# A fused graph, attention and expert layer: when the early expert results are added to the output, and how edge groups and early tiles are paired

### What does this kernel compute?

```python
xn = layernorm(x)
x = x + gnn(xn, W_rel, src, dst, edge_type, edge_weight) + mix(xn)
# gnn:  out[dst] += edge_weight * (xn[src] @ W_rel[edge_type])
# mix:  linear attention, two layer norms and a 256-256 MLP
xf = layernorm(x)
w, i = top_k(xf @ Wg + bg, 2); w = softmax(w)
for e in range(8):
    out += w_dense[:, e] * (gelu(xf @ W1[e] + b1[e]) @ W2[e] + b2[e])   # 256 -> 1024 -> 256
x = x + out
```

### Which lines change?

The edge groups 58 to 97 are spread over 16 steps with 2 or 3 groups each (one early tile a step), where 20 steps had 2 each. The other four early tiles come behind the late dispatch's ranks, without edge groups. The results of the first 14 early tiles are no longer added as they come: ACT stores each to a DRAM buffer. When the last gathers have left part of the ring free, SP loads them back there in two pieces (tiles 0 to 11 and 12 to 13). POOL issues no add and no scatter of the fourth dispatch inside the gather loop: behind the last gather it issues that dispatch's ten scatters and then six stashed adds, each waited for; behind the late dispatch's scatters it adds the last six early results straight from yo, again each waited for; the other eight stashed adds stand one before each expert's late tiles. The token indices of the early tiles are kept in one column each, POOL's loop over the experts is unrolled, and SP's padding stores are interleaved with the loads of the four moved tiles. Before the late tiles, DVE waits for the direct adds. The diff, with lines of context cut and without assertions:

```diff
--- before.py
+++ after.py
@@ -48,13 +48,17 @@
 EARLY = KG + RB * (ROUNDS + 2)
-STEPS = (NG - EARLY) // BLK
+EDGE_STEPS = 16
+POST = 4
+STEPS = EDGE_STEPS + POST
+STASH = EDGE_STEPS - 2
 VISITS = STEPS // VT
@@ -66,6 +70,18 @@
+def first_group(n):
+    return EARLY + (NG - EARLY) * n // EDGE_STEPS
+def stashed(n):
+    return min(STASH, GT * max(0, first_group(n + 1) - (NG - SL)))
+STASH_STEPS = [n for n in range(EDGE_STEPS - 1) if stashed(n) > stashed(n - 1)]
@@ -73,8 +89,6 @@
     r = DISPATCH[d][1]
-    if r is None:
-        return EARLY + BLK * 6 + SL - 1
     return KG + RB * (r + 3) + (5 if d == LAST_D - 1 else SL + 1)
@@ -99,6 +114,7 @@
         range_dram = nc.dram_tensor("group_ranges", [2, NG, 2], I32, kind="Internal").ap()
+        early_dram = nc.dram_tensor("early_results", [STASH * P, C], F32, kind="Internal").ap()
         slot_dram = nc.dram_tensor("expert_rows", [SLOT_ROWS, ROW], F32, kind="Internal").ap()
@@ -168,6 +184,7 @@
         ring = late.take(SL * GT * C).rearrange("p (s j c) -> p s j c", s=SL, j=GT)
+        stash = ring[:, 2:2 + -(-STASH // GT)].rearrange("p s j c -> p (s j) c")[:, 0:STASH]
         xin = late.take(ROW)
@@ -244,7 +261,7 @@
         steprow = sb("steprow", [P, VISITS, VT], I32)
-        toki = sb("toki", [P, 2], I32)
+        toki = sb("toki", [P, 1 + STEPS], I32)
@@ -323,6 +340,9 @@
         tile_added = sem("tile_added")
+        early_stored = [sem(f"early_stored{b}") for b in range(2)]
+        stash_loaded = [sem(f"stash_loaded{n}") for n in STASH_STEPS]
+        direct_added = sem("direct_added")
         dve_r, dve_c, dve_e, dve_f, dve_g, dve_w, dve_d, dve_p, dve_m = (
@@ -418,11 +438,23 @@
             sp.wait_ge(plan_ready, 1)
-            for n in range(STEPS):
+            def load_step(n):
+                if n == STEPS:
+                    return load_tile(PAD_ROW, STEPS, 0)
                 load_tile(sp.value_load(steprow[0:1, n // VT, n % VT:n % VT + 1], min_val=0, max_val=PAD_ROW), n, 0)
+            early_v = early_dram.rearrange("(n p) c -> p n c", p=P)
+            for n in range(EDGE_STEPS + 1):
+                load_step(n)
                 if n == 1:
                     store_group(LAST_D)
-            load_tile(PAD_ROW, STEPS, 0)
+                if n - 2 in STASH_STEPS:
+                    lo, hi = stashed(n - 3), stashed(n - 2)
+                    sp.wait_ge(down_made[0], n - 1 + ONE)
+                    for b in range(2):
+                        sp.wait_ge(early_stored[b], 16 * (hi // 2))
+                    sp.dma_start(stash[:, lo:hi], early_v[:, lo:hi]).then_inc(stash_loaded[STASH_STEPS.index(n - 2)], 16)
@@ -435,10 +467,17 @@
+            load_step(EDGE_STEPS + 1)
             sp.wait_ge(counts_ready, 3)
...
                 sp.dma_start(slot_dram[bass.ds(n + e * CAP, P), :], padrows[:, :]).then_inc(pads_sent, 16)
+                if e == X // 2 - 1:
+                    load_step(EDGE_STEPS + 2)
+            for n in range(EDGE_STEPS + 3, STEPS + 1):
+                load_step(n)
+            sp.wait_ge(tile_turned[0], STEPS + 1 + ONE)
+            sp.wait_ge(meta_ready[0], STEPS + 1 + ONE)
             sp.wait_ge(pads_sent, 16 * X)
@@ -514,14 +553,22 @@
-            def add(n):
-                pool.wait_ge(result_ready[0], n + 1 + ONE)
-                if n:
-                    pool.wait_ge(added[0], 16 * n)
+            def add_early(n, rows_in, done):
                 pool.indirect_dma_start(
-                    out=out[:, :], out_offset=bass.IndirectOffsetOnAxis(ap=toki[:, n % 2:n % 2 + 1], axis=0),
-                    in_=yo[:, n % 2, :], in_offset=None, compute_op=ALU.add).then_inc(added[0], 16)
+                    out=out[:, :], out_offset=bass.IndirectOffsetOnAxis(ap=toki[:, 1 + n:2 + n], axis=0),
+                    in_=rows_in, in_offset=None, compute_op=ALU.add).then_inc(done, 16)
+            def add_stashed(k):
+                pool.wait_ge(stash_loaded[next(i for i, n in enumerate(STASH_STEPS) if k < stashed(n))], 16)
+                add_early(k, stash[:, k, :], added[0])
+                pool.wait_ge(added[0], 16 * (k + 1))
+            def add_direct(k):
+                pool.wait_ge(result_ready[0], k + 1 + ONE)
+                add_early(k, yo[:, k % 2, :], direct_added)
+                pool.wait_ge(direct_added, 16 * (k + 1 - STASH))
@@ -533,7 +580,7 @@
                         .then_inc(gathered[q % SL], 16)
-                for d in range(EARLY_D):
+                for d in range(LAST_D):
                     if q == sent_group(d):
@@ -541,12 +588,10 @@
                     pool.wait_ge(out_stored, 16 * LAST_D)
-                n, r = divmod(q - EARLY - LEAD, BLK)
-                if n >= 0 and r == BLK - 1:
-                    add(n)
-            for n in range((NG - EARLY - LEAD) // BLK, STEPS - 1):
-                add(n)
+            scatter(LAST_D)
+            for k in range(STASH - X):
+                add_stashed(k)
             cnt = pool.alloc_register("pool_count")
@@ -564,16 +609,17 @@
             pool.sem_inc(all_sent, 1)
-            add(STEPS - 1)
+            for k in range(STASH, STEPS):
+                add_direct(k)
             pool.wait_ge(out_ready, 1)
-            pool.wait_ge(added[0], 16 * STEPS)
...
             pool.wait_ge(counts_ready, 3)
-            with pool.Fori(0, X) as e:
-                pool.load(cnt, tilesi[0:1, bass.ds(e, 1)])
-                with pool.Fori(0, pool.snap(cnt, min_val=1, max_val=NT)) as i:
+            for e in range(X):
+                add_stashed(STASH - X + e)
+                pool.load(cnt, tilesi[0:1, e:e + 1])
+                with pool.Fori(0, pool.snap(cnt, min_val=1, max_val=NT)):
                     n = pool.snap(k, min_val=0, max_val=X * NT)
@@ -751,12 +797,18 @@
-            for n in range(STEPS):
+            visited = {}
+            def store_result(n):
+                act.wait_ge(result_ready[0], n + 1 + ONE)
+                act.dma_start(early_dram[n * P:(n + 1) * P, :], yo[:, n % 2, :]).then_inc(early_stored[n % 2], 16)
+            def step(n):
                 v = n // VT
...
                     act.load(e_reg, visite[0:1, v:v + 1])
-                    e = act.snap(e_reg, min_val=0, max_val=X - 1)
-                gelus(e, n, 0)
+                    visited[v] = act.snap(e_reg, min_val=0, max_val=X - 1)
+                gelus(visited[v], n, 0)
                 if n == 1:
@@ -766,6 +818,8 @@
                     halved(LAST_D)
+                if 1 <= n <= STASH:
+                    store_result(n - 1)
                 if n % VT == VT - 1:
@@ -773,7 +827,8 @@
+            for n in range(EDGE_STEPS):
+                step(n)
             act.load(cnt, latei[0:1, 0:1])
@@ -789,6 +844,8 @@
             act.activation(table_use[:, :], eps[:, :], ACT.Gelu)
+            for n in range(EDGE_STEPS, STEPS):
+                step(n)
             act.reg_mov(k, 0)
@@ -1096,14 +1153,15 @@
             turn(0, 0)
-            for n in range(STEPS):
+            def step(n):
                 v = n // VT
...
                     pe.wait_ge(weights_loaded[v % 2], 32 * (v // 2 + 1))
-                q = EARLY + BLK * n
+                groups = range(first_group(n), first_group(n + 1)) if n < EDGE_STEPS else ()
                 up(n, w1, 0)
-                group(q)
+                for q in groups[:1]:
+                    group(q)
                 if n == 2:
@@ -1113,12 +1171,15 @@
                 turn(n + 1, 0)
-                group(q + 1)
+                for q in groups[1:]:
+                    group(q)
                 if n == 2:
...
                     weights_done(v % 2)
+            for n in range(EDGE_STEPS):
+                step(n)
@@ -1628,8 +1691,8 @@
-            def result(ch, e, b, y, seg):
-                ch.link(dve.tensor_copy(toki[:, y:y + 1], meta[:, b, TOK - C:TOK - C + 1]))
+            def result(ch, e, b, y, n, seg):
+                ch.link(dve.tensor_copy(toki[:, 1 + n:2 + n], meta[:, b, TOK - C:TOK - C + 1]))
                 ch.link(dve.tensor_tensor(yt, down_bank[:, 0:C], eb2[:, bass.ds(e, 1), :].rearrange("p o c -> p (o c)"),
@@ -1638,9 +1701,11 @@
                 dve.wait_ge(down_made[0], n + (1 + ONE))
-                if n >= 2:
-                    dve.wait_ge(added[0], 16 * (n - 1))
-                result(ch_m, e, n % 2, n % 2, 0)
+                if n >= STASH + 2:
+                    dve.wait_ge(direct_added, 16 * (n - STASH - 1))
+                elif n >= 2:
+                    dve.wait_ge(early_stored[n % 2], 16 * (n // 2))
+                result(ch_m, e, n % 2, n % 2, n, 0)
@@ -1648,27 +1713,31 @@
             e_regs = (e_reg, dve.alloc_register("dve_expert_odd"))
-            e = None
-            for n in range(STEPS):
+            visited = {}
+            def step(n):
                 v = n // VT
...
                     dve.load(e_regs[v % 2], visite[0:1, v:v + 1])
-                last_e, e = e, dve.snap(e_regs[v % 2], min_val=0, max_val=X - 1) if n % VT == 0 else e
```

(32 more changed lines are left out.)

### Where does the old version spend its time?

One profiled execution on the slowest core, in us unless ns is written; L12 is line 12 of the kernel. 1 busy time (PEld: TensorE's weight loads), 2 busy tenths in 40 slices (PEclk: granted clock), 3 DMA queues, 4 the chain that ended last, 5 costly groups with the idle time before them and its releaser, 6 DMA issues.

```text
span 1020.4 us, 19439 instructions
## 1 busy us (share of the span) xinstructions
PE 836.7 (82%) x4834; PEld 720.7 (71%) x4835; DVE 507.6 (50%) x1798; ACT 323.1 (32%) x744; POOL 556.8 (55%) x586
## 2 busy tenths in 40 slices
PE   4887899778676876759999799898269999999995
PEld 2444677667465665648888688787269899899994
DVE  4674345687888777765455344444212322222221
ACT  2443222244432534213222122122023333333431
POOL 4452777777777676577777777773221211121211
PEclk9999999998997898789999999999579999999997
DMA  8877633333434243274666566666224352524221
GB/s 293 356 324 287 212 115 104 107 105 101 131 103 129 88 129 94 84 270 139 193 192 213 177 189 206 181 203 212 76 62 114 72 162 45 191 36 119 36 37 21
DMA packets 57491, 150.75 MB, mean 148 GB/s; under 512 B 11495, under 2 KB 34535, under 8 KB 49416
## 3 DMA queue, kind: packets, MB, share of 16 engines
q0 software_dynamic: 29120, 65.45, 24.9%
q1 hardware_dynamic: 22336, 44.64, 12.3%
q10 hardware_dynamic: 5960, 39.80, 10.3%
HBM read 105.70 MB, written 44.15 MB: 147 GB/s over the span
## 4 chain that ended last, share of the span: by engine, by line
PE 42%; DVE 17%; POOL 15%; issue 12%; DMA 5%; DVEq 5%; ACT 1%; ACTq 1%; SPq 1%; POOLq 0%
PE banks L1076 13%; PE banks L1068 12%; POOL ys L532 11%; PE banks L869 6%; PE banks L827 4%; DMA out<-scratch,toki 3%; DVE oh L1289 2%; PE banks L894 2%; POOL expert_rows L512 2%; DVE scratch L1383 2%; DVE scratch L1357 2%; POOL out L522 1%; DVEq L1275 1%; DMA ln2b<-in_vecs 1%; PE banks L817 1%
## 5 line engine op out<-in xcount | busy, mean ns | idle before, releaser
L532 POOL DMA_INDIRECT ys<-rel_messages,idx x392 | 376.9, 962 | 139.7 <-issue 129.4
L750 ACT ACTIVATE ys<-banks,eb1T 128x128 f32<-128x128 f32 x432 | 155.4, 367 | 362.7 <-PE banks L1068 338.2
L869 PE MATMUL banks<-ys,oh 128*128 128x256 f32 x784 | 205.6, 409 | 52.8 <-DVE oh L1289 52.8
L869 PEld LDWEIGHTS banks<-ys,oh 128*128 128x128 f32 x784 | 152.7, 204 | 86.2 <-issue 66.7
L580 POOL DMA_INDIRECT out<-scratch,toki x34 | 52.6, 1548 | 211.8 <-DVEq L1748 205.4
L1289 DVE TENSOR_SCALAR oh<-iota,dstf,ew 128x128 f32 x392 | 110.6, 359 | 38.3 <-issue 11.6
L1068 PE MATMUL banks<-ys,xnT 128*128 128x128 f32 x896 | 111.9, 284 | 7.7 <-ACT ys L750 6.4
L1068 PEld LDWEIGHTS banks<-ys,xnT 128*128 128x128 f32 x896 | 109.0, 199 | 10.8 <-ACT ys L750 7.7
L1068 PE MATMUL banks<-ys,xn 128*128 128x128 f32 x832 | 100.0, 277 | 6.5 <-ACT ys L750 6.5
L1068 PEld LDWEIGHTS banks<-ys,xn 128*128 128x128 f32 x832 | 96.9, 192 | 8.9 <-ACT ys L750 8.0
L1076 PE MATMUL banks<-xnT,ys 128*128 128x256 f32 x448 | 101.3, 379 | 0.0
(11 more groups left out here) (218 smaller groups left out, 930.9 us busy)
## 6 DMA issues: line engine op xcount, KB each, us to landing
rel_messages<-ys SPq DMA_DIRECT2D x24, 1024.0 KB, 4.5
xnT<-in_ew ACTq DMA_DIRECT2D x18, 1024.0 KB, 6.7
xn<-in_ew ACTq DMA_DIRECT2D x18, 1024.0 KB
ys<-expert_rows SPq DMA_DIRECT2D x56, 132.0 KB, 2.6
ys<-rel_messages,idx POOLq DMA_INDIRECT x392
out<-acc SPq DMA_DIRECT2D x5, 640.0 KB, 3.6
acc<-in_x SPq DMA_DIRECT2D x1, 1280.0 KB, 14.8
expert_rows<-padrows SPq DMA_DIRECT2D x9, 132.0 KB, 1.7
```

The source lines that it names most:

```text
L532: pool.indirect_dma_start(out=ring[:, q % SL, j, :], out_offset=None, in_=y_dram[:, :], in_offset=bass.IndirectOffsetOnAxis(ap=idx[:, c:c ...
L750: act.activation(h[:, m, :], up_banks[m % UB][:, m // UB * P:m // UB * P + P], ACT.Gelu, bias=eb1T[:, bass.ds(e, 1), m:m + 1].rearrange("p ...
L869: mm = pe.matmul(banks[:, bass.ds(p % 2, 1), 0:C], oh[:, k % 2, j, :], ring[:, slot, j, :] if isinstance(slot, int) else ring[:, bass.ds(s ...
```

### How long did it take before?

| what | us |
|---|---|
| median of 3 runs (lowest, highest) | 1020.17 (1019.88, 1021.36) |
| the profiled execution's own time | 1022.15 |
| its span in the trace | 1020.4 |
| PE busy | 836.7 (82%) |
| PE busy from 748 to 1020 us, in the 34 late tiles | 253.0 |
| POOL busy | 556.8 (55%) |
| DVE busy | 507.6 (50%) |
| ACT busy | 323.1 (32%) |
| 392 gathers on POOL, busy (mean of one) | 376.9 (0.96) |
| 20 early adds on POOL, busy (mean of one) | 32.3 (1.62) |
| 34 late adds on POOL, busy (mean of one) | 52.6 (1.55) |
| 40 scatters of the four early dispatches on POOL, busy | 40.1 |

### Faster or slower?

Change in run time: +3.4%.

The changed kernel takes 1054.42 us (median of 4 runs, 1052.73 to 1057.67) against 1020.02 us (median of 4) beside it: a ratio of 1.0335, 95% interval 1.0308 to 1.0363, so 34 us slower. The trace's span went from 1020.4 to 1054.0 us, 33.6 us more. The page of the changed kernel, its lines on engines and on the costliest groups; where the former kernel had one line for 20 early adds (L522), there are now L557 with the ring as source (14 stashed adds) and, further down and not shown, with yo (6 direct adds).

What follows compares the result with a forecast made beforehand. PE and POOL were taken as nearly full in the edge stretch, the lead there then spent on POOL's serial queue. 1020 us, plus 6 for later late tiles and 3 for border adds, gave about 1029 us, between 1006 and 1043.

Steps and rivals of the forecast that it cites:

- The edge stretch ends some 35 us earlier: Gather loop without adds: last gather near 649 us instead of 693, edges end near 668 us instead of 704.
- Six stashed adds ahead of the late dispatch: On POOL behind ten scatters: about 27 us, 4.4 us apart; POOL's small power starts near 690 us, not 709.4 us.
- Six direct adds and four moved tiles: Behind the late dispatch's scatters: adds take about 27 us or more; first late tile near 756 us, about 6 us later.
- Eight stashed adds at the expert borders: On POOL where expert weights load, among the late tiles: may cost another 3 to 4 us in all.
- The way to the other side: Stashed adds overlap well, last dispatch near 675 us, late tiles near 742 us, kernel about 1012 us; chance of faster 0.33.

### Why was the prediction right about the direction and too small by 25 us?

The main cause of the outcome is that the early results' adds, each waited for before POOL goes on, were taken out of a stretch where they ran between gathers and put into three places where something waits for them: without all twenty of them the kernel took 1005.3 us, with them 1054.4 us, and 1020.0 us before the change. The forecast was 1029 us, in a range of 1006 to 1043 us. It had this cause in its sum, but two of its terms were too small, the second by far. Of the 25 us that it fell short, about 4 are a later start of the direct adds, about 8 the stretch from there to the first late tile, and about 12 the late tiles.

**The edge stretch ends some 35 us earlier: right.** The forecast put the last gather near 649 us and the end of the edges near 668 us. They came at 649.5 us and 671.6 us (706.8 us before the change).

**Six stashed adds ahead of the late dispatch: right in kind, 3 us short.** The forecast gave them 27 us and put POOL's small power for the late dispatch near 690 us. They ran from 664.4 us on, and the power came at 694.8 us. The fourth started 9.1 us behind the third, while the others followed each other in 4.0 to 4.5 us: the third, issued at 673.1 us, took 8.9 us to land, between a store of 640 KB issued at 671.6 us and 2 MB of expert weights asked for from 673.8 us on. DVE had been ready for it since about 674 us: it needs 2.5 us from its first statistics (706.66 us) to its last step ahead of the power (709.13 us) in the kernel before, and began them at 671.5 us in the changed one. With the six adds taken out the power started at 675.3 us and the late tiles 20.6 us earlier. Of the 35 us of lead this left 15.

On the length of one add, the Trainium skill, "DMA: Bandwidth & Descriptors", section "Anatomy of one DMA — SWDGE (gpsimd) path", fits 2.0 us and bytes / 436 GB/s for a DMA issued by GpSimd, an estimate of 2.3 us for 128 KB. The traces show more for these adds: a median of 3.8 us from issue to landing, 3.5 to 8.9 us in the changed kernel, and the measurement decides.

**Six direct adds and four moved tiles: the first mis-sized term.** The forecast took 30 us from the first direct add (put near 726 us) to the first late tile (near 756 us): six times the distance of two neighbouring adds, 27 us, and 3 us more. It took 37.7 us, from 730.0 to 767.7 us. Only the first three adds ran at that distance (4.1 us). From the fourth on each waits for a result of PE and DVE that could not begin in time, because PE's down product of the second moved tile had stood 7.9 us in wait of the first add; and the sixth, issued at 760.2 us beside 2 MB of weights asked for at 757.8 us, held DVE, and PE with it, until 767.7 us. So the chain was not six adds: it was the first add (3.8 us), 22 us of PE's work on the moved tiles behind it (735.5 to 757.6 us), and the sixth add (6.9 us), with the steps between them. The forecast let that PE work run beside the adds at no cost. Without the direct adds the first late tile started at 752.7 us, no earlier, since the moved tiles alone keep PE busy for 33.1 of the 37.2 us from 715.5 us to there. PE's clock adds to it: the down products behind the 7.9 us of wait took 6.69 us instead of 3.62 us, at a granted clock of 0.53 (735 to 742 us). That is up to 3.1 us, not tried by itself. The first up products behind the ranks were slow too, 5.39 us instead of 3.73 us (granted clock 0.69 from 714 to 720 us), but PE stood still for 7.9 us behind them, so no time was lost by it.

**Eight stashed adds at the expert borders: the second mis-sized term.** The forecast gave them 3 to 4 us in all. They cost 14.2 us by the traces: the 34 late tiles took 286.3 us with them, 272.1 us with these eight adds taken out, and 271.0 us before. With them taken out the kernel took 1037.2 us; the rest of that gain is a start 4.6 us earlier, which the edit doesn't explain. The forecast named no operation that would wait there. There are two: DVE holds back the tile's result until the former add is in, and with it PE's next down product; and it holds back the copy of the next tile's meta data until the former add is in, and SP loads the next rows only behind that copy. At a border one tile's add, then the stashed add, then the next tile's add stand in line, and the expert weights are on their way at the same time. The down products of two tiles start 7.2 us apart where nothing disturbs them; what the longer intervals have above that adds up to 9.2 us before the change (seven of them, 8.2 to 8.8 us) and to 22.8 us behind it (ten, 8.5 to 12.0 us).

**What no step of the forecast had: the losses aren't separate.** The three groups of adds taken out one at a time gave 13.5, 17.2 and 3.8 us, 34.5 us together; taken out at once they gave 49.1 us. The border adds cost 14 us of the late tiles' time where these start at 763 to 768 us, and 24.5 us where they start at 730 to 732 us (kernels without the other twelve adds: 1029.1 us with the border adds, 1005.3 us without). So each repair of the middle stretch was partly given back. Taking out the six direct adds moved the late tiles by 15.0 us and the end by 3.8 us; letting the first late tile begin without a wait for them moved it by 6.9 us, and the kernel took 1053.4 us. In the trace with only the border adds, one tile's own add was put 0.9 us ahead of a weight load and DVE could go on only 8.5 us later instead of about 4. The late tiles took 271 to 272 us in all kernels without border adds, at starts of 732, 749 and 763 us, so an earlier start costs nothing by itself; with border adds they took 286 to 296 us. How early they start doesn't order these by itself, as far as single traces tell: 291.7 us from a start at 747 us, but 294.6 us from one at 761 us. What the three kernels near 295 us share (starts at 730, 753 and 761 us) is that PE had stood still for less than 1 us ahead of the first late tile; in those with 286.3 and 291.7 us it had waited 9.0 and 7.3 us there. Why such a start makes the borders longer is argued from single borders; it wasn't isolated.

**The way to the other side.** The forecast named a late dispatch that starts near 675 us, with 1012 us as the result. The dispatch starts there only when the six stashed adds are taken out, and then the kernel takes 1040.9 us, since the direct adds and the border adds remain.

**What the rest of the change is worth.** Without any early add the changed kernel takes 1005.3 us. That isn't what pairing 2 or 3 groups with a tile and moving four tiles gives, since the kernel before was not run without its adds; it is what this arrangement would give if the adds cost nothing: 15 us under the kernel before (ratio 0.9836, 0.9800 to 0.9873). Half of the lead goes to the moved tiles themselves: without the adds POOL's small power came 34.7 us earlier than before the change, but the first late tile only 17.2 us earlier, as PE now works on four tiles in a gap in which it had waited 16.7 us for rows.

The waits themselves were not taken away, as the adds may touch the same output rows; every kernel without an add is also without its transfer, so what the wait alone costs isn't shown apart. The Trainium skill, "DMA: Bandwidth & Descriptors", section "Rules for kernel authors", says that another write landing between an accumulate's read and its write is lost, and to wait for the earlier DMA's semaphore; no run here shows that.

### What carries over to other kernels?

An operation that has to be waited for costs its whole latency wherever the queue it stands in is next on the path, whatever its busy time: 20 adds of 1.6 us of POOL's time cost this kernel 49 us. Before moving such a chain, look for who waits for the engine behind its new place (here a 1.2 us power, the buffers of the next results, and the load of the next tile's rows), and price a chain that alternates with results by both. Don't count a gain in one stretch until the next one has been timed with the earlier start, since transfers that meet at another moment may take it back.

### What did the runs show of the hardware?

The same add of 128 KB to the output took from 3.5 to 8.9 us from issue to landing in one execution, with a median of 3.8 us; the long ones read in the timelines (8.9 us at 673.09 us in the changed kernel, 8.4 us at 811.84 us in the kernel with border adds only) stood beside a load of 2 MB of weights. PE did nothing from 672.75 to 696.62 us in the changed kernel, its granted clock was 0.50 (1.2 GHz) between 680 and 714 us, and the first 32 up products behind that took 5.39 us instead of 3.73 us.
